# Comparison numbers of an edge count read from a PSUM bank, and one bank less for the sums of a graph aggregation

**Profile.** One profiled execution on the slowest core, in us unless ns is written; L12 is line 12 of the kernel. 1 busy time (PEld: TensorE's weight loads), 2 busy tenths in 40 slices (PEclk: granted clock), 3 DMA queues, 4 the chain that ended last, 5 costly groups with the idle time before them and its releaser, 6 DMA issues. The chain is left out here.

```text
span 8911.3 us, 85432 instructions
## 1 busy us (share of the span) xinstructions
PE 6837.1 (77%) x22034; PEld 4295.8 (48%) x22034; DVE 4851.6 (54%) x8553; ACT 3688.1 (41%) x9689; POOL 5147.4 (58%) x4954
## 2 busy tenths in 40 slices
PE   5688888888882999974477777777775499999916
PEld 4333333333371666643233344443444388888815
DVE  5455555555545988717666666666655523333215
ACT  3466666666520222223355555555542133333303
POOL 3677777777705222114377777777760177777760
PEclk8555555555556999987666666666676599999968
DMA  4533333333334111115333333333332422222219
GB/s 139 158 101 101 102 101 101 102 102 101 97 116 135 43 48 52 38 62 160 93 97 97 96 97 97 97 97 97 97 86 87 121 65 69 66 66 66 66 23 344
DMA packets 557882, 865.24 MB, mean 97 GB/s; under 512 B 115953, under 2 KB 422596, under 8 KB 557106
## 3 DMA queue, kind: packets, MB, share of 16 engines
q0 software_dynamic: 210368, 480.82, 19.9%
q1 hardware_dynamic: 347062, 379.21, 12.9%
HBM read 641.91 MB, written 219.29 MB: 97 GB/s over the span
## 5 line engine op out<-in xcount | busy, mean ns | idle before, releaser
L718 PE MATMUL part<-rows,spread 128*128 128x256 f32 x6656 | 3366.8, 618 | 938.8 <-DMA rows<-h,row 308.9
L718 PEld LDWEIGHTS part<-rows,spread 128*128 128x128 f32 x6656 | 1535.4, 281 | 2652.7 <-issue 1753.5
L692 DVE TENSOR_TENSOR agg<-agg,part 128x256 f32 x3328 | 1402.0, 421 | 1755.2 <-PE part L718 1458.7
L675 POOL DMA_INDIRECT rows<-h,row x1664 | 1758.5, 1057 | 535.5 <-issue 498.4
L675 POOL DMA_INDIRECT rows<-f,row x1664 | 1659.1, 997 | 534.6 <-issue 499.3
L743 ACT ACTIVATE spread<-iota,place 128x128 f32<-128x128 f32 x3328 | 1017.9, 388 | 1989.3 <-PE part L718 1803.0
L1743 POOL DMA_INDIRECT rows<-gat,src x1122 | 1091.0, 972 | 341.9 <-issue 341.9
L749 ACT ACTIVATE spread<-spread,weight 128x128 f32<-128x128 f32 x3328 | 1017.4, 388 | 13.6
L1819 PE MATMUL hid_ps<-ft,w 128*128 128x256 f32 x3136 | 714.7, 381 | 21.8 <-ACT hid L1870 14.0
L1829 PE MATMUL y_ps<-w,hid 128*128 128x256 f32 x3136 | 708.7, 379 | 0.0
L1819 PEld LDWEIGHTS hid_ps<-ft,w 128*128 128x128 f32 x3136 | 592.9, 191 | 105.6 <-ACT hid L1870 18.9
(11 more groups left out here) (373 smaller groups left out, 6230.1 us busy)
## 6 DMA issues: line engine op xcount, KB each, us to landing
x<-x SPq DMA_DIRECT2D x56, 896.0 KB, 9.7
expert_rows<-y SPq DMA_DIRECT2D x196, 256.0 KB
made<-expert_rows SPq DMA_DIRECT2D x14, 3584.0 KB
rows<-f,row POOLq DMA_INDIRECT x1664, 2.8
rows<-h,row POOLq DMA_INDIRECT x1664, 2.8
f<-f SPq DMA_DIRECT2D x28, 896.0 KB, 4.1
rows<-gat,src POOLq DMA_INDIRECT x1122
xbuf<-zero SPq DMA_DIRECT2D x128, 128.0 KB, 2.6
```

The costliest lines, as they stand in the source:

```text
L675: pool.indirect_dma_start(out=rows[:, u, :], out_offset=None, in_=table, in_offset=bass.IndirectOffsetOnAxis(ap=q.row[:, p:p + 1], axis=0) ...
L692: nc.vector.tensor_tensor(sum_t, sum_t, part[:, p % NB, 0:D], ALU.add).then_inc(added, 1)
L718: nc.tensor.matmul(part[:, p % NB, 0:D], spread[:, p % (2 * BANKS), :], rows[:, u, :], start=True, stop=True).then_inc(multiplied, 1)
```

**Timings so far.**

- time, median of 3 runs: 8920.46 us (8917.94 to 8922.85)
- profiled execution: 8913.03 us, span 8911.3 us
- busy: PE / weight load / DVE: 6837.1 (77%) / 4295.8 (48%) / 4851.6 us (54%)
- busy: ACT / POOL: 3688.1 (41%) / 5147.4 us (58%)
- second aggregation, first to last gather issued: 4375.1 to 6639.2 us

**Computes.**

```python
def _segment_sum(src, seg, n):
    return jax.ops.segment_sum(src, seg, n)

# second graph convolution, on h = layernorm(x) @ W
h = jnp.einsum('nd,df->nf', x, W)
row, col = (A_indices[0], A_indices[1])
gathered = A_values[:, None] * h[col]
agg = jax.ops.segment_sum(gathered, row, num_segments=12500)
...
# attention, later: it needs its 131,072 edges sorted by target, and how many each target has
agg = jax.ops.segment_sum(msg, dst, num_segments=M)
```

**Patch.** In the second aggregation VectorE first copies the numbers 0 to 127 into a PSUM bank of their own, and the tally's comparison reads them there. The other operand of the comparison, the fields of the edges (bf16), stays in SBUF. The bank comes from the sums, which have six instead of seven. The first comparison waits for the copy. The first aggregation, which has no tally, keeps its eight banks.

```diff
-        NB = BANKS - 1 if tally else BANKS
+        NB = BANKS - 2 if tally else BANKS
         part = s.ps("part", [P, NB, 512])
         if tally:
             COLS = 5
             tallies = -(-GCH // COLS)
             hot, count_ps = s.sb("hot", [P, 2, COLS, 2, P], BF16), s.ps("count_ps", [P, 512])
-            hot_done, tallied, worded = s.sem("hot_done"), s.sem("tallied"), s.sem("worded")
+
+            iota_ps = s.ps("iota_ps", [P, 512])
+            hot_done, tallied, worded, iota_done = (s.sem(n) for n in ("hot_done", "tallied", "worded", "iota_done"))
...
+                if tally:
+                    nc.vector.tensor_copy(iota_ps[:, 0:P], k.iota[:, :]).then_inc(iota_done, 1)
                 if not begun:
                     nc.vector.memset(agg[:, :, :], 0.0).then_inc(ready, 1)
...
                         n, at = len(cols(g)), cols(g)[0]
-                        nc.vector.tensor_tensor(hot[:, g % 2, 0:n, :, :], bc(bc(k.iota[:, :], 2, 1), n, 1), bc(tally.fields[:, at:at + n, :], P, 3),
+                        if g == 0:
+                            dve.wait_ge(iota_done, 1)
+                        nc.vector.tensor_tensor(hot[:, g % 2, 0:n, :, :], bc(bc(iota_ps[:, 0:P], 2, 1), n, 1), bc(tally.fields[:, at:at + n, :], P, 3),
                                                 ALU.is_equal).then_inc(hot_done, 1)
```

**After the run.** The kernel now needs 1.1% less time.

The changed kernel takes 8824.91 us (median of 6 runs, 8816.05 to 8830.31) against 8918.25 us for the one before (6 runs, 8916.57 to 8922.85): ratio 0.9894, 95% interval 0.9881 to 0.9907. It is 93 us faster; forecast were 55 us, and the range began at 8838. In the two profiled executions the span fell from 8911.3 to 8824.1 us.

What follows compares the result with a forecast made beforehand. The prediction took GpSimd, issuing 1664 row gathers one behind the other, to bound the second aggregation. Removing the comparison's stalls gave 8920 - 55 = 8865 us, range 8838 to 8898.

Steps and rivals of the forecast that it cites:

- the place and the mechanism: Second aggregation, about 2265 us: VectorE operations with both inputs in SBUF stretch GpSimd's gathers; one SBUF input was expected not to.
- the stalls under the comparison: Tally comparison of L704 in the second aggregation: 205 x 0.27 = 55 us expected to leave the path, one for one.
- the bank taken from the sums: Sums of the second aggregation: losing the seventh bank should cost nothing, as TensorE would need to fall five sums behind.
- 185 us worked out for the total: All gather stalls of the second aggregation: (1057 - 946) ns x 1664; 208 groups at 0.63 + 0.27 us gave 187 us.
- The stalls from the key steps: Gathers stretched under the sort's key step (L472), second aggregation: about 0.63 us per group, expected to stay.
- The forecast's own second estimate: Comparison's part of the stalls by time shares, 301 us of comparisons against about 415 us of key steps: 78 us.

**Why the prediction was wrong in size.**

The forecast was 55 us less, to 8865 us, with 8838 to 8898 as its range; measured were 93 us less, 8824.9 us.

What was right: the place and the mechanism. GpSimd's gathers of 128 rows each pace the second convolution's aggregation, and VectorE's comparison of the edges with the numbers 0 to 127, both in SBUF, held back the gather under it. With the numbers in PSUM, the stalls under the comparison (a gather's length beyond the 0.947 us that it takes undisturbed) went from 68 us (204 of 205 gathers stretched) to nothing, though the comparison takes 1.49 us as before. That is the main cause of the 93 us. Runs isolate it: with the comparison left out from the third group on the kernel took 8837 us, 12 us above the 8825 of the change; made twice from SBUF, it took 8964 us; made twice from PSUM, 8793 us, with not one gather stretched under it. So the load on VectorE is not what matters; the second SBUF input is.

This is what the Trainium skill states (SBUF — State Buffer, section "Who interferes with whom"): a VectorE instruction with two SBUF inputs contends with a GpSimd instruction that reads SBUF, and one with at most one SBUF input, outside the two-port modes, does not. The traces agree, for a gather whose row indices stand in SBUF. The same section adds that a `tensor_tensor` had not been seen to stall DMA, and infers as the reason that making descriptors needs the write side. These indirect gathers were stalled by it, 204 of 205; whether it is the reading of their row indices that is held, no run shows.

That the bank taken from the sums would cost nothing was right: with six banks alone and the comparison still in SBUF the kernel took 8918.7 us, ratio 0.9998 (0.9988 to 1.0007).

What failed are two terms of the sum.

1. The stalls under the comparison were put at 0.27 us in each of 205 groups, 55 us. They were 68 us. The 0.27 us was read from one group and is right for 175 of the 205; in 25 groups, most of which end their sort step with copies from PSUM or with the sign flips of L456, the gather started earlier in the comparison and lost 0.6 to 1.0 us. That 0.63 us under a key step and 0.27 us under the comparison in each of 208 groups gave 187 us, against 185 us worked out for the total (183 by the sum over all gathers), looked like a proof and was none: errors cancelled. The stalls under the key steps were 109 us, over some 170 groups, and not 208 times 0.63 = 131 us; those under the comparison were 12 us more than reckoned, and another 6 us, under the sort's flips mostly, were not in the sum.

2. The stalls from the key steps were forecast to stay, without a reason given: they fell from 109 to 92 us. How much a gather loses under the first operation of a key step (the minimum of key pairs, L472, 1.22 us) depends on where in it the gather starts: 0.65 us at an offset of 0.4 to 0.5 us, 0.82 us at 0.2 to 0.3, 0.14 us at 0.9 to 1.0, which is about 1.08 us less the offset. In most groups the offset did not change (the median is 0.43 us before and 0.45 after): there VectorE waits about 0.8 us for the group's last gather just ahead of the key step, which sets the offset anew. The gain came from a few tens of groups: starts 0.5 us or more into the operation rose from 28 to 51 of 173, starts under 0.3 us fell from 21 to 9, and groups without that wait rose from 14 to 28. The reading is that a stall taken away shifts VectorE's steps against GpSimd's beat of 1.25 us, and so changes other stalls. Moved ahead of the sort steps, the comparison from PSUM cost 37 us against the change (8862 us), with 118 instead of 92 us of these stalls and a stage 29 us longer. And with the comparison made twice from PSUM, where the wait was gone in 160 of 170 groups, they fell to 44 us, which made the kernel with more work the fastest. That the fall is not due to the banks is shown: with six banks alone these stalls were 111 us, and with seven banks and no comparison 96; that it is due to the shift as such rests on these two runs and on the offsets, since no kernel changed the offset and nothing else.

68 + 17 us are 85 of the 86 us that the stage lost in the profiled executions. The medians differ by 93 and the profiled executions by 87 us, because the profiled execution of the kernel before was 5 us under its median and that of the changed kernel 1 us over. The forecast's own second estimate, by shares of the time in such operations, was 78 us, nearer but by luck: it too let the key steps' stalls stay, and was 10 us over the 68. The range, 27 us to the fast side, had room for either error alone (13 and 17 us) and not for both.

**What to carry to other kernels.**

Where GpSimd issues indirect DMAs back to back, look for gathers that are longer than the usual one and ask what VectorE was doing when they started. An operation with both inputs in SBUF cost GpSimd up to about 1.2 us a time here (the longest gather, with the comparison made twice from SBUF, took 2.13 us), or nothing, as the maximum of key pairs (L473) did, depending on when the gather started; moving one input to PSUM freed the gather at no cost to VectorE (1491 against 1492 ns), if a bank can be spared. Sum the stalls over all groups rather than multiplying one group's, split them by the operation that caused them, and expect the others to change too (here by 17 us when 68 were removed): leave room for it in the range.

**What was not expected of the hardware.**

- The pace between stalls is very even: in seven kernels the stage less its stalls was 2081.4 to 2081.7 us for 1664 gathers, 1.25 us each (0.95 busy, 0.30 issue).
- A gather held by an operation with two inputs in SBUF ends about 0.82 us after that operation does; a free one takes 0.95 us from its start. So one that starts in the operation's last 0.13 us or so loses nothing: 171 gathers started under L473, a median of 1.09 us into its 1.23 us, and none was stretched.
- Holds end to end let a gather through at the seam. The second of two comparisons from SBUF cost 30.7 us where the first cost 68.9.
- Operations that read PSUM held no gather: of the 27 or 28 that began under the copies from PSUM (L466) in each of the seven kernels none was stretched, nor any of the 456 that began under the sums (one input in PSUM, one in SBUF) in the changed kernel.
- Two inputs in SBUF are not the only hold. The sort's scaling of 2048 keys (L461, a `tensor_scalar` whose input, output and one factor per partition are in SBUF) stretched all 7 gathers that started under it in the kernel before, 4.9 us. It also caught gathers that had started before it: with the comparison made twice from PSUM, 5 gathers that began 0.34 us ahead of L461 lost 0.79 us each, while of the 128 that began 0.2 to 0.5 us ahead of L472 in the same kernel none was stretched. One of the five:

```profile
5701.80 1.74 POOL L678 DMA_INDIRECT rows<-h,row  x1 [0.30 <-issue]
5701.81 0.42 DVE L695 TENSOR_TENSOR agg<-agg,part 128x256 f32 x1 [0.21 <-PE part L727]
5702.14 1.28 DVE L461 TENSOR_SCALAR key<-key,sign 128x2048 f32<-128x2048 f32 x1
```

- More work made the kernel faster: 302 us more on VectorE, holding nobody, took 32 us off (8793 against 8825 us); the stalls under the key steps were 44 us instead of 92.
